# Graph layers on one core: masks of the last stage by VectorE, propagation two tiles behind, and a new order at the start

**Profile.** The page is one execution under the profiler, slowest core; times in us unless marked ns, Lnnn a source line. Parts: engine busy times, 40 slices in busy tenths (PEclk is TensorE's granted clock), DMA queues, the critical chain, the costliest instruction groups (busy, mean ns, idle before and its releaser), DMA issues.

```text
span 587.3 us, 7953 instructions
## 1 busy us (share of the span) xinstructions
PE 534.2 (91%) x3341; PEld 206.7 (35%) x3341; DVE 361.9 (62%) x535; ACT 263.4 (45%) x297; POOL 30.5 (5%) x32
## 2 busy tenths in 40 slices
PE   7578997998998998998988998999889999999997
PEld 6322223343223353323233223355334444333332
DVE  3888789548989538989747989547968400100000
ACT  3387964524665534656444655434244652000000
POOL 2400000211000110000100000022000000000000
PEclk9778999999999999999999999999999999999999
DMA  8978000000000000000000000000000000000000
GB/s 309 403 259 259 26 1 0 1 2 1 0 1 1 2 0 2 1 1 0 1 1 1 1 2 1 0 1 0 2 1 1 1 0 1 1 0 1 0 15 22
DMA packets 5634, 19.42 MB, mean 33 GB/s; under 512 B 608, under 2 KB 608, under 8 KB 5600
## 3 DMA queue, kind: packets, MB, share of 16 engines
q1 hardware_dynamic: 5600, 18.93, 8.9%
HBM read 18.40 MB, written 0.52 MB: 32 GB/s over the span
## 4 chain that ended last, share of the span: by engine, by line
PE 66%; DVE 22%; ACT 7%; issue 4%; POOL 1%; DMA 0%; DVEq 0%; ACTq 0%
PE PROD L789 11%; PE X L1054 9%; DVE X L1350 9%; PE PROD L1054 9%; PE X L781 7%; PE S L809 6%; ACT big L467 4%; DVE tops L1609 2%; PE X L1045 2%; PE X L1033 2%; DVE big L1362 2%; ACT big L524 1%; PE M L644 1%; PE M L743 1%; DVE big L1359 1%
## 5 line engine op out<-in xcount | busy, mean ns | idle before, releaser
L467 ACT ACTIVATE big<-X,v 128x1024 f32<-128x1024 f32 x128 | 141.7, 1113 | 103.7 <-PE X L781 103.0
L1350 DVE SCALAR_TENSOR_TENSOR X<-wB,v,aB 128x1024 f32<-128x1024 f32 x128 | 163.4, 1293 | 27.6 <-ACT big L467 26.3
L789 PE MATMUL PROD<-big,Wh 128*64 128x512 f32 x512 | 135.3, 610 | 1.5 <-ACT big L467 1.3
L781 PE MATMUL X<-nadj,bigI 128*64 128x512 bf16 x512 | 78.3, 385 | 22.4 <-DVE X L1350 22.0
L781 PEld LDWEIGHTS X<-nadj,bigI 128*64 128x64 bf16 x512 | 25.4, 109 | 105.2 <-DVE X L1350 72.8
L809 PE MATMUL S<-big,onesf 128*32 128x512 f32 x400 | 53.3, 604 | 2.4 <-DVE big L1362 2.4
L789 PEld LDWEIGHTS PROD<-big,Wh 128*64 128x64 f32 x512 | 31.6, 137 | 52.2 <-issue 30.3
L1054 PE MATMUL PROD<-big,Wh 128*64 128x512 f32 x128 | 30.6, 594 | 0.0
L394 POOL TENSOR_TENSOR rr<-var,mhalf 128x8 f32<-128x8 f32 x8 | 14.5, 1818 | 300.2 <-DVE var L1211 300.2
L1054 PE MATMUL PROD<-nadj,Wh 128*64 128x512 f32 x128 | 30.0, 593 | 0.0
L1054 PE MATMUL X<-big,Wh 128*64 128x512 f32 x128 | 28.6, 595 | 0.0
(11 more groups left out here) (294 smaller groups left out, 567.2 us busy)
## 6 DMA issues: line engine op xcount, KB each, us to landing
big<-in_adjT SPq DMA_DIRECT2D x28, 512.0 KB, 6.8
aB<-in_adjT SPq DMA_DIRECT2D x4, 512.0 KB, 6.4
cst<-in_cst SPq DMA_DIRECT2D x1, 537.0 KB, 7.9
x<-in_xT SPq DMA_DIRECT2D x1, 512.0 KB, 3.8
out<-x SPq DMA_DIRECT2D x2, 256.0 KB, 2.0
late<-in_late SPq DMA_DIRECT2D x1, 272.5 KB, 5.5
cst<-in_cst SPq DMA_DIRECT2D x1, 263.0 KB, 2.8
```

Source lines behind the costliest of these rows:

```text
L467: act.activation(prob[:, t % U, :], X[t % 2][:], ACT.Exp, bias=v2[l % 2][:, k:k + 1]).then_inc(p_ready, 1)
L781: last = pe.matmul(X[t % 2][feat(side), hh * BANK:(hh + 1) * BANK], bigI[:, feat(side)], nadj[:, k, half_cols(c, hh)], start=False, stop=T ...
L789: last = pe.matmul(PROD[c][feat(hh), :], Wh[l % 2][:, k, :], prob[:, t % U, hh * BANK:(hh + 1) * BANK], start=k == 0, stop=k == NB - 1)
L1350: dve.scalar_tensor_tensor(X[t % 2][:], wB[:, cols(c)], v8[l % 2][:, k:k + 1], aB[:, cols(c)], ALU.max, ALU.add).then_inc(x_written, 1)
```

**Timings so far.**

| what | us |
|---|---|
| time, median of 3 (590.89 to 593.36) | 592.87 |
| the profiled execution's own time | 589.29 |
| its span | 587.3 |
| TensorE busy in the span | 534.2 (91%) |
| VectorE busy | 361.9 (62%) |
| ScalarE busy | 263.4 (45%) |

**Computes.**

```python
# layers 0 to 3 (L0, L1, two inside L2), each on h
Wh = h @ W
e = leaky_relu(u[:, None] + v[None, :])          # u, v: two projections of Wh
att = softmax(where(adj > 0, e, -9e15), axis=1)
h_new = elu(att @ Wh)
# the last stage (L3)
scores = k @ q.T / sqrt(8)
a = adj * softmax(scores);  a = a / a.sum(-1)
result = a;  fact = 1
for i in (2, 3):
    a = a @ a;  fact *= i
    result = result + a / fact
x = x + result @ h
```

**Patch.** In the last stage TensorE keeps the mask products of eight tiles of the first half (0, 1, 3, 4, 6, 7, 9, 10); VectorE multiplies the other 24 kept tiles by the adjacency, three of them (2, 5, 8) between its row maxima. TensorE propagates tile s - 2 in round s rather than s - 1. Because the second half's masks are now read later, its kept tile k lies over block k - 3 of `nadj`, the first three in other buffers, and its exponential waits for the mask of three tiles earlier. In layer 0 the second chunk's row copies come after the first chunk's shifts, loads use more staging slots, three 8-bit copies go from ScalarE to VectorE, TensorE gets repeated products (`repeat`, results unused) at the start and between level products, and the order in its first half changes.

```diff
         def by_product(s):
-            return s < 11 or s >= NB
+            return s < 11 and s % 3 != 2
...
-        SLOT_OF = [n % SLOTS for n in range(NB)] + [(7, 8, 4, 5, 6)[j % 5] for j in range(NB)]
+        SLOT_OF = [n % SLOTS for n in range(NB)] + [(7, 8, 0, 1, 2, 3, 4, 5, 6, 7, 8, 4, 5, 6, 7, 8)[j] for j in range(NB)]
...
         def kept(c, k):
-            return att[c][:, (k + CB) % NB if c == 0 else k, :]
+            if c and k < 2:
+                return aB[:, k * CH:(k + 1) * CH]
+            if c and k == 2:
+                return g[:].rearrange("p c n -> p (c n)")
+            return att[c][:, k - 3 if c else (k + CB) % NB, :]
...
         def by_dve(n):
-            return n < NB and n % 3 == 0
+            return n % 3 == 0 if n < NB else n in (NB + 11, NB + 13, NB + 15)
...
             adjacency8(1)
             adjacency8(2)
+            adjacency8(4)
+            adjacency8(5)
             w_row(0)
             w_broadcast(0)
-            adjacency8(4)
-            adjacency8(5)
-            w_row(1)
-            w_broadcast(1)
...
                 shift_rows(l, 0, 4 if l else 2)
+                w_row(2 * l + 1)
                 if l == 0:
                     adjacency8(NB + 2)
+                    w_broadcast(1)
                     adjacency8(NB + 3)
...
             def attention(s):
                 act.wait_ge(s_ready, s + 1)
+                if s >= NB + 3:
+                    act.wait_ge(a_masked, masked_before(s - 3))
...
                         chunk_levels(0, jb)
+                        if jb in (9, 10, 12, 13):
+                            repeat(X[1][:, BANK:CH], 2)
...
-            for n in range(NCH):
-                w_rows(n)
-                w_broadcast(n)
+            pe.wait_ge(adj_ready, 1)
+            repeat(X[1][:, BANK:CH], 6)
+            w_rows(0)
+            repeat(X[1][:, BANK:CH], 3)
+            w_broadcast(0)
+            repeat(X[1][:, BANK:CH], 10)
...
                     chunk_levels(1, 0)
                     chunk_levels(1, 1)
+                    w_broadcast(1)
+                    repeat(PROD[0], 6)
...
-                            if p == 6:
+                            for i in range(2):
+                                if p < NB // 2 - 1:
+                                    mask(0, 0, k + 2 + i)
+                                else:
+                                    mask(0, 1, i)
+                            if p == 5:
+                                chunk_levels(1, NB - 2)
+                                chunk_levels(1, NB - 1)
+                            sums(0, 0, k + 1)
+                            for jb in range(4 + k if p else 2, 6 + k if p < 5 else 0):
+                                chunk_levels(1, jb)
+                            if p == 5:
                                 shift_products(0, 2, 4)
...
-                if s:
-                    absorb(s - 1)
+                if s > 1:
+                    absorb(s - 2)
...
+            absorb(2 * NB - 2)
             absorb(2 * NB - 1)
...
-            for h in range(4 * CB):
+            for h in range(EARLY):
                 part_maxima(h)
+            for s in range(LOW_AT):
+                for h in range(EARLY + A_ROUND * s, EARLY + A_ROUND * (s + 1)):
+                    part_maxima(h)
+                if s and not by_product(s - 1):
+                    masked(s - 1)
             max_parts(1)
-            for s in range(NB):
+            for s in range(LOW_AT - 1, 2 * NB):
                 if not by_product(s):
                     masked(s)
-            row_reciprocals(0)
-            scaled(0)
+                if s == NB + 4:
+                    row_reciprocals(0)
+                if s == NB + 8:
+                    scaled(0)
             restored(0)
```

More of the change, by code:

```diff
@@ L543, in _ @@
                 shift_rows(l, 0, 4 if l else 2)
+                w_row(2 * l + 1)
                 if l == 0:
                     adjacency8(NB + 2)
+                    w_broadcast(1)
                     adjacency8(NB + 3)
-                if l:
-                    w_row(2 * l + 1)
                 for k in range(NB):
@@ L551, in _ @@
                     if l == 0 and k % 2 and k < 12:
-                        adjacency8(NB + 3 + k)
-                        adjacency8(NB + 4 + k)
+                        for n in (NB + 3 + k, NB + 4 + k):
+                            if not by_dve(n):
+                                adjacency8(n)
                     if l == 0 and k == 13:
@@ L888, in _ @@
                 features(n)
-            for n in range(NCH):
-                w_rows(n)
-                w_broadcast(n)
+            pe.wait_ge(adj_ready, 1)
[4 more added lines that the diff above has]
+            repeat(X[1][:, BANK:CH], 10)
             for l in range(GAT):
                 top_levels(l)
-                if l:
-                    w_rows(2 * l + 1)
+                w_rows(2 * l + 1)
                 repeat(M, 17 if l else 8)
@@ L918, in _ @@
                             products(0, 0, k + 1)
-                            if p == 6:
-                                shift_products(0, 2, 4)
[L921 to L929, removed]
+                            for i in range(2):
[10 more added lines that the diff above has]
+                            if p == 5:
+                                shift_products(0, 2, 4)
                             continue
@@ L1467, in convert @@
                 dve.wait_ge(ld_adj[SLOT_OF[n]], 16 * uses(n))
-                if n < NB - 1:
+                if n != NB - 1:
                     mask_words(n)
@@ L1475, in _ @@
             clip(0)
-            convert(1)
             variance(0)
             clip(1)
+            convert(1)
             convert(2)
@@ L1488, in _ @@
             weight_norms()
[L1489 to L1495, removed]
+            convert(4)
+            features(0)
+            for i in range(2):
+                feature_rows(0, i)
+            convert(5)
+            row_parts(0)
+            features(1)
+            for i in range(2):
+                feature_rows(1, i)
+            convert(6)
+            convert(7)
+            row_parts(1)
             convert(8)
@@ L1529, in _ @@
                             for n in range(NB + (5 if k > 1 else 4) + k, NB + 6 + (k if k else -1)):
-                                mask_words(n)
+                                convert(n)
                         if k == 13:
@@ L1629, in masked @@
                 dve.wait_ge(a_ready, s + 1)
-                dve.scalar_tensor_tensor(kept(0, s), nadj[:, s, cols(0)], 1.0, kept(0, s), ALU.add,
+                c, jb = s // NB, s % NB
+                dve.scalar_tensor_tensor(kept(c, jb), nadj[:, jb, cols(c)], 1.0, kept(c, jb), ALU.add,
                                          ALU.mult).then_inc(a_masked, 1)
```

**Outcome.** New time over old: 0.9845, so faster.

The changed kernel took 583.19 us, median of 4 runs (581.34 to 583.70), against 592.44 us before (590.89 to 593.36): a ratio of 0.9845, with a 95% interval of 0.9813 to 0.9876, that is 9.25 us less. The profiled execution of the changed kernel took 583.52 us with a span of 581.7 us. TensorE is busy 532.9 us (534.2 before), VectorE 385.0 (361.9), ScalarE 261.2 (263.4). TensorE's sum hides the masks that left it, because the added repeats fill it again: without them it is 524.8.

The account below looks back on a forecast made before the run. TensorE was taken as the bound in the last stage's second half. Savings of 6.4 (second half), 0 (first half) and 3.5 us (layer 0) sum to 9.9 off 592.9, so 583.0 us, range 579 to 588.

Parts of the forecast that it names:

- Second half, 6.4 us: Last stage, second half: mask products leave TensorE, a tile falls from 1.72 to 1.29 us, saving 6.4 us after 0.5 off.
- The slower case that was feared: Last stage, second half: VectorE masks in series with exponentials, 2.24 us a tile, 599 us; slower by over 0.5% given 0.04.
- VectorE's mask fits below the tile: Last stage, second half: VectorE's mask, taken as a two-operand pass of 1.22 us, just fits below the 1.29 us tile.
- First half, "Net nothing": Last stage, first half: three masks leaving TensorE save 1.3 us, tile 8's mask delays scores about 1.2 us; net nothing.
- Propagation two tiles behind hides exponential plus mask: Last stage, second half: propagating two tiles behind hides exponential plus mask, about 2.2 us.
- Layer 0, 3.5 us: Start of layer 0: row copies 1.2 us, clock lifted by repeats 1.3, fewer adjacency copies and earlier levels 1; together 3.5.
- the 1.2 us counted: Layer 0, 30 to 43 us: second chunk's row copies leave ScalarE's path, VectorE soon limits; 1.2 us saved.
- the 1.3 us put down to the added repeats and the clock: Layer 0, up to 52 us: added repeats lift the clock from 0.78 and 0.81, an estimated 1.3 us saved.
- Layers 1 to 3 unchanged: Layers after layer 0, before the last stage: they stay as they are, with no term in the sum.
- its 2.2 us: Layer 0 without the clock term: 1.2 us for moved row copies, 1 us for fewer adjacency copies and earlier second-chunk levels.

**Why the prediction came out as it did.**

The time was predicted as 583.0 us and measured as 583.19. The main cause of the gain is the one forecast: TensorE's mask products left the last stage. With the last stage's edits alone put into the kernel before, it took 584.17 us against 592.29, and the stretch from the stage's first exponential to the final propagation took 59.80 us against 64.60, 4.8 us less; it is the same in the whole change (59.82). But the sum was forecast as 6.4 us for the second half of the last stage, 0 for its first half and 3.5 for layer 0. It came out as 4.8 us for the last stage, 2.9 for layer 0 and 1.1 for the layers between, which had no term. This is counted against a profiled execution of before of 592.41 us, close to the median: in the profiled execution of the changed kernel layer 0 ends 2.9 us earlier (132.95 to 130.06), layers 1 to 3 take 1.1 us less (299.56 to 298.46) and the last stage 4.8 us less.

- *Second half, 6.4 us for sixteen tiles of which each loses 0.43 us of mask products, less 0.5 us.* Right. A tile went from 1.72 to 1.29 us, and with the second half's masks on VectorE and none between the maxima the whole stage was 6.1 us shorter (64.60 to 58.47). The slower case that was feared, masks in series with exponentials at 2.24 us a tile, did not come.
- *VectorE's mask fits below the tile.* Right: 1.22 us against 1.29.
- *First half, "Net nothing".* This step failed. The three masks between the row maxima cost 1.35 us net (59.82 against 58.47 us without them). TensorE stood still 0.40, 0.39 and 1.47 us ahead of the three propagations by the trace's brackets, 2.7 us from row start to row start, for 1.3 us of mask products saved. The forecast had seen the delay of tile 8's mask ahead of the last maxima, 1.2 us, but not that TensorE would stop at the propagation instead: the product that waits for the last maxima (455.40) came with no idle time ahead. And it had not seen the two smaller waits. The Trainium skill, in "PSUM — Partial Sum Buffer", section "Engine vs sequencer instructions", calls VectorE's queue strictly first in, first out and says that matmuls start and complete in program order; the trace agrees, as the mask started at 452.60 us only behind three maxima and TensorE's propagation at 453.96 only behind the mask.
- *Propagation two tiles behind hides exponential plus mask in the second half.* Not needed there, and needed where it was not counted. With propagation one tile behind, the second half took 24.1 us, and two behind 24.6 us, since scores already run two rounds ahead. In the first half the distance pays: one tile behind, TensorE waited 2.76 us for each of the three masks between maxima, the clock fell after two of the waits, and the kernel took 592.01 us, all of the gain lost. Two behind hides most of these waits, not all.
- *Layer 0, 3.5 us.* Over-sized by 0.6 to 1.1 us: 2.4 and 2.9 us against the two profiles of before. The first tile was written at 41.64 us instead of 43.02 and 42.64, 1.0 to 1.4 us earlier for the 1.2 us counted. What failed is the 1.3 us put down to the added repeats and the clock. With the repeats taken out of the changed kernel, layer 0 ended at 129.27 us, 0.8 us earlier than with them, although TensorE ran at the lower level until about 31.3 us: the level products of that stretch wait for ScalarE's copies (0.55 us at 34.34, and as much at 36.69 in the kernel before). With the repeats, the same start gave 130.06 us in an execution whose clock was at 0.50 from 28 to 31 us, and 129.37 us in one, with the start's edits alone, whose clock stayed at 1.00. So in these executions the repeats gained nothing at the high clock and cost 0.8 us when it fell. The clock behind the first tile, from 43 to 52 us, was 1.00 in all five profiles with the new start, without repeats too, and 0.62 to 0.81 in the three with the old. What is left without the repeats, 3.2 to 3.7 us, comes from the new order, the staging slots and the moved copies together; which of them gave it was not tried.
- *Layers 1 to 3 unchanged.* Unchanged in instructions, not in time. The turn from layer 2 to 3 took 7.51 us in one profile of the kernel before and 10.12 us in another, with the clock at 0.50 of full speed for 4 us in the second; in the changed kernel's profile it took 9.15 us. This is why the first two profiles differ by 5.8 us while the medians differ by 9.25, and why the last stage's edits alone gained 8.1 us in time for 4.8 in the stage: their profiled execution had the short turn. Why a kernel has the short or the long turn was not tried and stays open.

So the forecast hit partly by balance: 1.6 us too much for the last stage and 0.6 us for layer 0, and 1.1 us more than counted from the clock at one turn. Within layer 0 the terms balanced too, as the order gave more than its 2.2 us and the repeats less than nothing.

**What to carry to other kernels.**

When two engines share masks, what counts is the round that ends last on either: moving 0.43 us of work per tile off TensorE pays nearly in full (6.1 us for sixteen tiles) where the other engine's 1.22 us fit in a round of 1.29, and loses where they stand behind 1.8 us of maxima. Set the distance between producing and consuming by the longest queue ahead of the producer, not by its own duration. Products added to hold a clock up are work themselves: ask first whether the slow products are what anything waits for. And profile the kernel before twice: a turn of unchanged code that varies by 2.6 us is half as large as the main term that is being explained.

**What the runs showed of the hardware that was not expected.**

TensorE's clock at a turn is not a property of the program alone. With the same wait of 1.98 us ahead of it, the granted clock at the turn from layer 2 to 3 stayed at 1.00 in one execution of the kernel before and went to 0.50 in another, which cost 2.6 us. The Trainium skill, in "TensorE: Matmul & The Clock Gate", section "What's actually happening", says that the same kernel can show different numbers of slow matmuls at its start from run to run; the two profiles show the like at a turn in mid-kernel, with 1.26 and 2.32 us for the same 20 products. After waits of 2.76 us the clock fell in two cases of three (0.66 from 441 to 446 us, 0.77 from 452 to 458) and not in the third, and after waits of 0.4 us and of 1.47 us the products that followed in the changed kernel kept their 0.60 to 0.63 us. A clock of 1.00 in a window can also be a gap in the record: without the added repeats the trace says 1.00 from 28 to 31 us, and two level products take the 0.42 us there that they take elsewhere at 0.50.
